# Row maxima of two key chunks from a difference matmul, a ReLU and one combined VectorE operation, with a deeper pipeline for the probabilities, in an attention and soft-MoE block

## The chip, the core and the metric

The kernel runs on one core of a Trainium2 chip. The time is device microseconds of one execution, the median of several runs. One execution is also profiled; its rows are quoted below. Engines: PE (TensorE), PEld (its weight loads), DVE (VectorE), ACT (ScalarE), POOL (GpSimd), SP (SyncE, which issues the DMAs here).

## What is computed

A transformer block with adaptive layer norm on x of shape (2, 2048, 512): causal attention with 16 query heads of width 32 over 4 key and value heads, then a soft mixture of 16 experts. The change is in the attention, cut here to what matters:

```python
q = q * cos + rotate_half(q) * sin
k = k * cos + rotate_half(k) * sin
attn = jnp.einsum('bikgd,bjkd->bkgij', qg, k) * scale
attn = jnp.where(causal, attn, jnp.finfo(dt).min)
p = jax.nn.softmax(attn.astype(jnp.float32), axis=-1).astype(dt)
out = jnp.einsum('bkgij,bjkd->bikgd', p, v).reshape(b, t, H * D)
```

b is 2, t is 2048. The softmax subtracts each query row's maximum, and the kernel computes that maximum in a pass of its own.

## The kernel before

Everything runs in a loop over the two batches, each in four phases that end with a barrier of all engines (end_phase): preparation, projections with attention, output projection with layer norm, and the mixture. In attention the five engines run five hand-written programs that meet at semaphores; each engine works in the order of its program.

Attention goes head by head, 16 per batch, each in 20 units (score_units): a unit is two key tiles of 128 against up to 512 queries, that is 1024, 896 or 384 columns of probabilities. For a unit u: PE makes the transposed scores in one of two PSUM pairs (scores, L1588, masks L1591); ACT takes the exponential into one of four float32 buffers p32 (L819), after PE has finished with that buffer (a wait on pv_done); p_hi, the upper half of each word, is read in place as bfloat16; p_lo = p32 - p_hi is made by POOL or DVE, as the list ON_POOL says (L667, L1186; 7 of 10 units on POOL while there are maxima to take, 2 of 5 in the last two heads); PE multiplies both parts by the values (values, L1610), LAG = 2 steps behind the scores. After a head ACT evacuates the sums (L808), DVE makes the reciprocal (L1174), POOL normalises in two steps (L652, L655). After four heads, in the steps 9 to 17 of the next head, DVE splits the four outputs into two float16 parts (L1205, L1208), and PE and ACT turn them (L1562, L801). A head in which this happens is called a splitting head below.

The row maxima of a head are taken two heads ahead, interleaved with these steps. Max unit (i, p) is query tile i against the key chunk p of 512: PE multiplies query rows by key rows into one of three PSUM banks, 5, 6 and 7 (score_rows, L1546, mask L1549), and DVE reduces it into row_max (take_maximum, L1164). There are 40 such units per head, two per step, for 14 heads of a batch. All users of the three banks stand in one list (maxima_ring), and before an item PE waits until the item three places earlier has been read (ring_free). At the end of a head DVE reduces its four chunk maxima to one row (L1170), PE turns it, ACT copies it, and a DMA writes it as one more row of q_stack.

Ahead of attention the projections come chunk by chunk: PE (L1537), DVE with bias and rotary factors (L1155, L1156), POOL's sum (L627), ACT's high half and POOL's low half (L644), then SP stores both halves to memory and loads them back as stacked rows of q_stack and k_stack (stack_chunk). The first two heads' maxima are taken there (L1220). After the last chunk SP loads x for the residual (x_st), then in every head the row of maxima (maxima_stored).

On PE one step of attention is: scores of unit u + 2, the max units of the step, values of unit u - LAG.

## Time and profile before

| | |
|---|---|
| time, median of 3 runs | 2986.91 us (2979.48 to 2987.01) |
| profiled execution | 2987.28 us, span 2985.5 us |
| busy: PE | 2483.4 us (83%) |
| busy: DVE | 1865.8 us (62%) |
| busy: POOL | 1336.3 us (45%) |
| busy: ACT | 1278.8 us (43%) |

The page cuts the span in 40 slices of 75 us. Each digit is the busy share in tenths, and PEclk is TensorE's granted clock (9: full, 2.4 GHz). Attention is in slices 5 to 11 and 24 to 30.

```profile
PE   6578888888735999999966888888874499999998
DVE  3548999999685333333636789899977633333363
ACT  1131656655625444443212265656562534444321
POOL 0035888888662000004732489888875300000374
PEclk9579999999876999999987999999997599999999
```

In the rows further below, a line of a group of instructions reads: line, engine, operation, output<-input, shapes, xcount | busy us, mean ns of one | idle us of the engine just before them, and what ended it. A row of the timeline reads: start us, us, engine, line, operation, output<-input, shapes, xcount [idle before <-what ended it]. A row of the windows reads: stretch, us, then busy us and (xcount) of PE, PEld, DVE, ACT and POOL, then granted clock, DMA share, GB/s.

### The profile page before, as it was taken

Reading aid. Unit: us, or ns where it says so; the run is one execution under the profiler, and the core shown is the slowest. Engines: PE = TensorE matmul, PEld = TensorE weight load, DVE = VectorE, ACT = ScalarE, POOL = GpSimd, SP = SyncE. Lnnn points to the kernel's source line nnn. Section 1 sums busy time; section 2 is a strip of 40 time slices with the busy share of each in tenths; the row PEclk is TensorE's granted clock in tenths of the full one; section 3 lists DMA queues with packets and bytes.
Section 4 is the critical chain, followed back from the end, with each engine's and each line's share of the span. In section 5 each row is a group of like instructions: output and inputs, shape, how many; then the busy total and the mean of one; then the engine's idle time right before and its main releaser. Section 6 shows DMA issues by size and latency. Waiting matters only on the chain.

```text
span 2985.5 us, 57990 instructions
## 1 busy us (share of the span) xinstructions
PE 2483.4 (83%) x20992; PEld 1424.3 (48%) x21016; DVE 1865.8 (62%) x2802; ACT 1278.8 (43%) x1834; POOL 1336.3 (45%) x880
## 2 busy tenths in 40 slices
PE   6578888888735999999966888888874499999998
PEld 3434555555512555554433355555552255555544
DVE  3548999999685333333636789899977633333363
ACT  1131656655625444443212265656562534444321
POOL 0035888888662000004732489888875300000374
PEclk9579999999876999999987999999997599999999
DMA  4222000000010122223432210000001022221343
GB/s 172 95 94 91 14 13 18 7 2 2 5 64 31 65 75 75 74 75 99 150 117 88 75 48 13 13 13 2 2 2 67 13 80 75 75 75 68 93 137 114
DMA packets 110845, 178.32 MB, mean 60 GB/s; under 512 B 15813, under 2 KB 61894, under 8 KB 108774
## 3 DMA queue, kind: packets, MB, share of 16 engines
q1 hardware_dynamic: 110278, 170.38, 17.4%
q8 instruction: 178, 2.92, 0.4%
q10 hardware_dynamic: 288, 4.19, 0.3%
q14 instruction: 101, 0.83, 0.1%
HBM read 109.39 MB, written 65.01 MB: 58 GB/s over the span
## 4 chain that ended last, share of the span: by engine, by line
PE 47%; POOL 25%; issue 15%; DVE 7%; ACT 2%; DMA 1%; DVEq 1%; POOLq 0%; SPq 0%; ACTq 0%
POOL p_lo L667 19%; PE ps L1704 11%; PE ps L1727 11%; PE ps L1768 4%; PE ps L1771 4%; PE ps L1769 4%; PE ps L1717 2%; PE ps L1537 2%; PE ps L1677 1%; PE ps L1474 1%; POOL xf L690 1%; PE ps L1745 1%; PE ps L1546 1%; POOL cos L652 1%; PE ps L1751 1%
## 5 line engine op out<-in xcount | busy, mean ns | idle before, releaser
L667 POOL TENSOR_TENSOR p_lo<-p 128x1024 f16<-128x1024 f32 (+2 forms) x424 | 777.1, 1855 | 172.8 <-ACT p L819 171.2
L819 ACT ACTIVATE p<-ps 128x1024 f32<-128x1024 f32 (+2 forms) x640 | 569.5, 895 | 334.3 <-PE ps L1610 330.9
L1164 DVE TENSOR_REDUCE row_max<-ps 128x1 f32<-128x512 f32 (+2 forms) x1120 | 610.2, 599 | 76.2 <-PE ps L1549 44.8
L727 POOL TENSOR_TENSOR o_th<-o_th,token_max 128x512 f32<-128x512 f32 x128 | 189.2, 1504 | 932.1 <-ACT token_max L964 838.1
L1546 PE MATMUL ps<-k_stack,q_stack 96*128 96x512 f16 (+3 forms) x1280 | 391.9, 358 | 88.9 <-DVE row_max L1164 67.9
L1610 PE MATMUL ps<-v_stack,p 128*128 128x65 f16 x4352 | 365.4, 197 | 48.1 <-POOL p_lo L667 46.9
L1588 PE MATMUL ps<-q_stack,k_stack 97*128 97x512 f16 (+3 forms) x1280 | 373.2, 362 | 35.5 <-ACT p L819 30.2
L1610 PEld LDWEIGHTS ps<-v_stack,p 128*128 128x128 bf16 x4352 | 316.5, 100 | 106.0 <-POOL p_lo L667 65.1
L1610 PE MATMUL ps<-v_stack,p_lo 128*128 128x65 f16 x4352 | 364.0, 197 | 0.0
L1704 PE MATMUL ps<-xn_th,mu_ring 128*128 128x512 f16 x1024 | 327.2, 387 | 11.9 <-ACT o_th L914 7.6
L1186 DVE TENSOR_TENSOR p_lo<-p 128x1024 f16<-128x1024 f32 (+1 forms) x216 | 313.8, 1458 | 29.5 <-ACT p L819 29.5
L1354 DVE TENSOR_REDUCE half_max<-l_st 128x1 f32<-128x1024 f32 x64 | 78.1, 1220 | 398.0 <-ACT l_st L909 398.0
L1727 PE MATMUL ps<-xln_h,o_tl 128*128 128x512 f16 x1024 | 320.2, 379 | 0.0
L1610 PEld LDWEIGHTS ps<-v_stack,p_lo 128*128 128x128 f16 x4352 | 302.9, 100 | 21.6 <-issue 4.0
L1546 PEld LDWEIGHTS ps<-k_stack,q_stack 96*128 96x128 f16 x1280 | 121.6, 99 | 268.5 <-DVE row_max L1164 152.8
L1424 DVE TENSOR_TENSOR o_tl<-o_th 128x512 f16<-128x512 f32 x128 | 162.5, 1281 | 93.8 <-ACT o_th L944 84.0
L1704 PE MATMUL ps<-xn_tl,mu_ring 128*128 128x512 f16 x512 | 198.1, 387 | 0.0
L1727 PE MATMUL ps<-xln_l,o_tl 128*128 128x512 f16 x512 | 194.1, 379 | 0.0
L1769 PE MATMUL ps<-so_l,o_th 128*128 128x512 f16 x512 | 193.9, 379 | 0.0
L1768 PE MATMUL ps<-so_h,o_th 128*128 128x512 f16 x512 | 193.7, 378 | 0.0
L1771 PE MATMUL ps<-so_h,o_tl 128*128 128x512 f16 x512 | 192.9, 377 | 0.0
L944 ACT ACTIVATE o_th<-o_th 128x512 f32<-128x512 f32 x128 | 79.0, 628 | 231.4 <-POOL o_th L727 231.4
...
## 6 DMA issues: line engine op xcount, KB each, us to landing
...
o_th<-logits_scratch SPq DMA_DIRECT2D x128, 256.0 KB, 3.0
...
q_stack<-qk_scratch SPq DMA_DIRECT2D x96, 128.0 KB, 2.8
...
```

The lines of the kernel that those rows point to most:

```text
L667: pool.tensor_tensor(p_lo[:, u % 4, 0:w], p32[:, u % 4, 0:w], p_hi[:, u % 4, 0:w], ALU.subtract).then_inc(lo_pool, 1)
L819: act.activation(p32[:, u % 4, 0:w], scores_of(u, w), ACT.Exp, scale=SM_SCALE).then_inc(exp_done, 1)
L1164: dve.reduce_max(row_max[:, (w // NA + AHEAD) % 2, i, p:p + 1], ps[:, RING_BANK["unit", w], 0:cols], AX.X).then_inc(a_max, 1)
L1186: dve.tensor_tensor(p_lo[:, u % 4, 0:w], p32[:, u % 4, 0:w], p_hi[:, u % 4, 0:w], ALU.subtract).then_inc(lo_dve, 1)
L1546: mm = pe.matmul(ps[:, bank, 0:w], q_stack[0:SROWS, g % 2, h, i * P:(i + 1) * P], k_stack[0:SROWS, g, p * BANK:p * BANK + w], start=True, ...
L1588: mm = pe.matmul(ps[:, bank, col:col + QC - q0], k_stack[:, g, kt * P:(kt + 1) * P], q_stack[:, g % 2, h, j * QC + q0:(j + 1) * QC], start ...
L1610: mm = pe.matmul(ps[:, 4, qt * VW:(qt + 1) * VW], part[:, u % 4, at:at + P], v_stack[:, g, kt, :], start=(kt == 0 and qt == 0 and part is ...
L1704: mm = pe.matmul(ps[:, q, :], mu_ring[:, t % 3, left, k, :], right[:, k, q * BANK:(q + 1) * BANK], start=(m == 0), stop=(m == 3 * KT - 1))
L1727: mm = pe.matmul(ps[:, 6, :], num_t[:, r, left, a, :], (xln_h, xln_l)[right][:, a, :], start=(a == 0 and left == right), stop=(a == NT - 1 ...
L1768: pe.matmul(ps[:, t % NB, :], c_hi[:, r, at], so_h[:, e, :], start=(e == 0), stop=False)
L1769: pe.matmul(ps[:, t % NB, :], c_hi[:, r, at], so_l[:, e, :], start=False, stop=False)
L1771: pe.matmul(ps[:, t % NB, :], c_lo[:, r, at], so_h[:, e, :], start=False, stop=(e == E - 1))
```

## The change

For most pairs of neighbouring key chunks, one max unit now covers both (12 pairs and 16 single units per head, max_units). The projections also make the difference of the two key chunks of each pair, split in halves like the keys, stored to memory and loaded as d_stack into space that the projections have left. For a pair (i, p) PE multiplies the query rows once by the first chunk's keys, as before, and once, a step earlier, by the key difference (score_gains, an item "diff" of the ring). ACT takes the Relu of the latter as float16 (gain_of), that is by how much the second chunk's score exceeds the first's. DVE then adds it to the first chunk's scores and takes the maximum in one instruction. The ring still has 40 such items per head; the units are spread over the 20 steps by a list of costs (MAX_STEP).

Besides, LAG goes from 2 to 3, a fifth buffer for p32 and p_lo is put where x_t was (UR = 5), 13 of 20 units' p_lo are on POOL in place of 14, and the load of x is cut in two, the second half after attention, since the fifth buffer lies where its data go.

```diff
-LAG = 2
+LAG = 3
+UR = 5
...
+        paired = [p for p in (0, 2) if p + 1 <= i // 4 and (p + 1 < i // 4 or i % 4 >= 2)]
...
+MAX_COST = [BANK if pair else min((i + 1) * P - p * BANK, BANK) + P // 2 for i, p, pair in MAX_UNITS]
+MAX_STEP = [sum(MAX_COST[:m]) * NU // sum(MAX_COST) for m in range(NA)]
...
-ON_POOL = [(u % 10 not in (2, 5, 8) if u < (H - AHEAD) * NU else u % 5 in (1, 3)) for u in range(UT)]
+ON_POOL = [(u % 20 not in (1, 4, 7, 10, 13, 16, 19) if u < (H - AHEAD) * NU else u % 5 in (1, 3)) for u in range(UT)]
...
-            at[u] += [("unit", n * NA + m) for m in range(k * NA // NU, (k + 1) * NA // NU)]
+            at[u] += [("diff", n * NQ + PAIRS_BEFORE[m]) for m in range(NA) if MAX_STEP[m] == k + 1 and MAX_UNITS[m][2]]
+            at[u] += [("unit", n * NA + m) for m in range(NA) if MAX_STEP[m] == k]
...
+        p32_r = [p32[:, r] for r in range(4)] + [spare[:, 0:4 * BANK].bitcast(F32)]
...
+                        sp.wait_ge(kd_lo, b * 2 + c // 2 + 1)
+                        load(kd_dram[c // 2].rearrange("a p t -> p a t"), d_halves[:, c // 2], st_kd)
...
-                load(x_st, x[b].rearrange("(t p) d -> p t d", p=P), ld_xr)
+                sp.wait_ge(st_kd, (b + 1) * 32)
+                sp.wait_ge(pj_sb, (b + 1) * NPJ)
+                for pair in range(2):
+                    for row, part in enumerate((0, 0, 1)):
+                        src = kd_dram[pair, part].rearrange("(h p) t -> p h t", p=DH)
+                        load(d_stack[pair][0][row * DH:(row + 1) * DH], src[:, 0:3], ld_kd)
+                        load(d_stack[pair][1][row * DH:(row + 1) * DH], src[:, 3:4], ld_kd)
+                load(x_st[:, 0:HT], x[b, 0:HT * P].rearrange("(t p) d -> p t d", p=P), ld_xr[0])
...
                 end_phase(sp, b, 1)
+                load(x_st[:, HT:NT], x[b, HT * P:T].rearrange("(t p) d -> p t d", p=P), ld_xr[1])
...
+                def difference(r):
+                    t0, t1 = (turned[:, T_SLOT[2 * r + a]] for a in range(2))
+                    pool.wait_ge(pj_sum, b * NCK + 2 * r + 2)
+                    pool.tensor_tensor(t1[:, 512:1024], t1[:, 0:512], t0[:, 0:512], ALU.subtract).then_inc(kd_sum, 1)
...
+                def gain_of(d, bank):
+                    act.wait_ge(a_diff, b * NDIFF + d + 1)
+                    if d >= 3:
+                        act.wait_ge(a_max, b * NM + pair_unit(d - 3) + 1)
+                    act.activation(gain[:, d % 3, :], ps[:, bank, :], ACT.Relu).then_inc(a_gain, 1)
...
-                        act.activation(p32[:, u % 4, 0:w], scores_of(u, w), ACT.Exp, scale=SM_SCALE).then_inc(exp_done, 1)
+                        act.activation(p32_r[u % UR][:, 0:w], scores_of(u, w), ACT.Exp, scale=SM_SCALE).then_inc(exp_done, 1)
...
                                 outputs_quarter(i // 4, i % 4, RING_BANK[kind, i])
+                            elif kind == "diff":
+                                gain_of(i, RING_BANK[kind, i])
...
+                    if pair:
+                        d = w // NA * NQ + PAIRS_BEFORE[w % NA]
+                        dve.wait_ge(a_gain, b * NDIFF + d + 1)
+                        settle(dve)
+                        dve.tensor_tensor_reduce(gain[:, d % 3, :], ps[:, RING_BANK["unit", w], :], gain[:, d % 3, :], 1.0, -3e38, ALU.add, ALU.max,
+                                                 row_max[:, (w // NA + AHEAD) % 2, i, p:p + 1]).then_inc(a_max, 1)
+                        return
...
+                def score_gains(g, h, i, p, bank):
+                    three, one = d_stack[p // 2]
+                    keys = three[:, g] if g < 3 else one[:, 0]
+                    diagonal = p + 1 == i // 4
+                    mm = pe.matmul(ps[:, bank, :], q_stack[0:SROWS, g % 2, h, i * P:(i + 1) * P], keys, start=True, stop=not diagonal)
+                    if diagonal:
+                        for a in range(i % 4, 4):
+                            mm = pe.matmul(ps[:, bank, a * P:(a + 1) * P], identb[:, :], (mask_qk if a == i % 4 else mask_all)[:, :],
+                                           start=False, stop=(a == 3))
...
+                    elif held and held[0] == "diff":
+                        pe.wait_ge(a_gain, b * NDIFF + held[1] + 1)
...
+                                if i == 0:
+                                    pe.wait_ge(ld_kd, (b + 1) * (12 * 16))
+                                ring_free((kind, i))
+                                score_gains(n // G, n % G, *MAX_UNITS[pair_unit(i) % NA][0:2], RING_BANK[kind, i]).then_inc(a_diff, 1)
```

## Rows read from the trace of the kernel before

**Rows 1.** The chain that ended last, by line, share of the span

```profile
POOL p_lo L667 19%; PE ps L1704 11%; PE ps L1727 11%; PE ps L1768 4%; PE ps L1771 4%; PE ps L1769 4%; PE ps L1717 2%; PE ps L1537 2%; PE ps L1677 1%; PE ps L1474 1%; POOL xf L690 1%; PE ps L1745 1%; PE ps L1546 1%; POOL cos L652 1%; PE ps L1751 1%
```

**Rows 2.** Windows: ordinary head, splitting head, the one behind it, one without maxima

```profile
385.80:416.90 31.10, 27.22 (x390) 17.73 (x387) 29.46 (x48) 19.02 (x25) 27.78 (x17) 1.00 0.05 15
416.90:455.10 38.20, 31.98 (x413) 20.75 (x409) 35.21 (x50) 22.54 (x29) 28.20 (x16) 0.91 0.05 13
455.10:487.90 32.80, 29.08 (x395) 19.01 (x394) 29.30 (x49) 19.04 (x26) 28.32 (x18) 0.95 0.05 14
760.50:787.40 26.90, 20.64 (x328) 14.68 (x328) 17.71 (x14) 18.10 (x24) 18.95 (x10) 0.94 0.01 2
```

**Rows 3.** Groups by line: maxima of the whole span; by form, of one head

```profile
L1164 DVE TENSOR_REDUCE row_max<-ps 128x1 f32<-128x512 f32 (+2 forms) x1120 | 610.2, 599 | 76.2 <-PE ps L1549 44.8
...
L1164 DVE TENSOR_REDUCE row_max<-ps 128x1 f32<-128x512 f32 x28 | 18.0, 678 | 0.3 <-PE ps L1546 0.2
```

**Rows 4.** Timeline of DVE and POOL, subtractions beside each other and alone

```profile
396.00 2.10 DVE L1186 TENSOR_TENSOR p_lo<-p 128x1024 f16<-128x1024 f32 x1
395.12 1.89 POOL L667 TENSOR_TENSOR p_lo<-p 128x1024 f16<-128x1024 f32 x1
2194.08 1.23 DVE L1186 TENSOR_TENSOR p_lo<-p 128x1024 f16<-128x1024 f32 x1 [0.79 <-ACT p L819]
2194.18 4.73 POOL L667 TENSOR_TENSOR p_lo<-p 128x1024 f16<-128x1024 f32 x2
415.18 2.46 POOL L667 TENSOR_TENSOR p_lo<-p 128x896 f16<-128x896 f32 x2
451.56 1.08 DVE L1186 TENSOR_TENSOR p_lo<-p 128x896 f16<-128x896 f32 x1
809.83 1.28 POOL L652 TENSOR_TENSOR sin<-sin 128x512 f32<-128x512 f32 x1 [2.13 <-DVE o_rec L1174]
394.11 1.06 POOL L655 TENSOR_TENSOR o_sb<-cos,o_rec 128x512 f32<-128x512 f32 x1
```

**Rows 5.** Line L1299 (duration ns min/median/max); timeline: one of it beside POOL

```profile
L1299 DVE TENSOR_TENSOR xn_tl<-ps,xn_th x32: 675/691/692, 911.7 to 2370.8; 128x512 f16<-128x512 f32 x32
...
914.50 0.68 DVE L1299 TENSOR_TENSOR xn_tl<-ps,xn_th 128x512 f16<-128x512 f32 x1
914.44 1.16 POOL L695 TENSOR_TENSOR xln_l<-xf,xln_h 128x512 f16<-128x512 f32 x1 [1.07 <-ACT xln_h L857]
```

**Rows 6.** Groups: exponentials, copies of 512; who waited for L1164 (us, times)

```profile
L819 ACT ACTIVATE p<-ps 128x1024 f32<-128x1024 f32 (+2 forms) x640 | 569.5, 895 | 334.3 <-PE ps L1610 330.9
...
L919 ACT ACTIVATE o_tl<-ps 128x512 f16<-128x512 f32 x128 | 72.9, 596 | 101.2 <-PE ps L1717 101.2
...
  PEld ps L1546: 152.8, 223
```

**Rows 7.** Windows in a splitting head; timeline: a split alone, at the batch's end

```profile
436.00:440.00 4.00, 1.79 (x18) 1.02 (x17) 4.00 (x4) 1.80 (x2) 4.00 (x2) 0.86 0.00 0
440.00:444.00 4.00, 3.64 (x26) 2.04 (x24) 3.21 (x5) 1.48 (x2) 2.03 (x2) 0.50 0.02 6
...
812.27 1.23 DVE L1205 CAST w_h<-w_l 128x2048 f16<-128x2048 f32 x1 [2.53 <-POOL w_l L655]
```

**Rows 8.** Timeline of PE, SP, POOL; DMA issues (KB, us to landing); POOL's sums

```profile
297.20 0.54 PE L1546 MATMUL ps<-k_stack,q_stack 96*128 96x512 f16 x2
291.30 0.39 SPq L405 DMA_DIRECT2D xn_tl<-in_L_attn_x_dram  x1
...
k_stack<-qk_scratch SPq DMA_DIRECT2D x24, 128.0 KB, 3.3
xn_tl<-in_L_attn_x_dram SPq DMA_DIRECT2D x2, 2048.0 KB, 8.1
...
835.58 1.15 POOL L684 TENSOR_TENSOR xf<-xn_th,xn_tl 128x512 f32<-128x512 f32 x1 [0.57 <-DVE xn_th L1238]
...
L627 POOL TENSOR_TENSOR o_th<-o_th 128x512 f32<-128x512 f32 x40 | 50.5, 1263 | 116.4 <-DVE o_th L1156 116.4
```

More of the change, by code:

```diff
@@ L70, with max_units @@
 LAST = [max(k for k, u in enumerate(UNITS) if u[0] == j) for j in range(4)]
-MAX_UNITS = [(i, p) for i in range(NT) for p in range(i // 4 + 1)]
+def max_units():
+    units = []
+    for i in range(NT):
+        paired = [p for p in (0, 2) if p + 1 <= i // 4 and (p + 1 < i // 4 or i % 4 >= 2)]
+        for p in range(i // 4 + 1):
+            if p in paired:
+                units.append((i, p, True))
+            elif p - 1 not in paired:
+                units.append((i, p, False))
+    return units
+MAX_UNITS = max_units()
 NA = len(MAX_UNITS)
+MAX_COST = [BANK if pair else min((i + 1) * P - p * BANK, BANK) + P // 2 for i, p, pair in MAX_UNITS]
+PAIRS_BEFORE = [sum(pair for _, _, pair in MAX_UNITS[:m]) for m in range(NA + 1)]
+NQ = PAIRS_BEFORE[NA]
+MAX_STEP = [sum(MAX_COST[:m]) * NU // sum(MAX_COST) for m in range(NA)]
 AHEAD = 2
 UT = H * NU
-ON_POOL = [(u % 10 not in (2, 5, 8) if u < (H - AHEAD) * NU else u % 5 in (1, 3)) for u in range(UT)]
+ON_POOL = [(u % 20 not in (1, 4, 7, 10, 13, 16, 19) if u < (H - AHEAD) * NU else u % 5 in (1, 3)) for u in range(UT)]
 POOL_BEFORE = [sum(ON_POOL[:u]) for u in range(UT + 1)]
@@ L110, with pair_unit @@
 NM = (H - AHEAD) * NA
+NDIFF = (H - AHEAD) * NQ
+PAIR_UNITS = [m for m in range(NA) if MAX_UNITS[m][2]]
+def pair_unit(d):
+    return d // NQ * NA + PAIR_UNITS[d % NQ]
 ROW_STEP = 1
@@ L255, in program @@
         neg_max = sb("neg_max", [P, NT], FP16, ctx)
+        gain = sb("gain", [P, 3, BANK], FP16, ctx)
         max_t = sb("max_t", [NT, P], FP16, ctx)
@@ L313, in program @@
         ctx.close()
-        ld_c, ld_small, ld_wmod, ld_mu, ld_x, ld_w, ld_xr, ld_parts, st_parts = (
-            sem(n) for n in ("ld_c", "ld_small", "ld_wmod", "ld_mu", "ld_x", "ld_w", "ld_xr", "ld_parts", "st_parts"))
+        ld_c, ld_small, ld_wmod, ld_mu, ld_x, ld_w, ld_parts, st_parts = (
+            sem(n) for n in ("ld_c", "ld_small", "ld_wmod", "ld_mu", "ld_x", "ld_w", "ld_parts", "st_parts"))
+        ld_xr = [sem(f"ld_xr_{r}") for r in range(2)]
         ld_b2, b2_clear, b2_split = sem("ld_b2"), sem("b2_clear"), sem("b2_split")
@@ L338, in program @@
             sem(n) for n in ("pj_ps", "pj_sb", "pj_sum", "pj_hi", "pj_lo"))
+        kd_sum, kd_hi, kd_lo, st_kd, ld_kd, a_diff, a_gain = (sem(n) for n in ("kd_sum", "kd_hi", "kd_lo", "st_kd", "ld_kd", "a_diff", "a_gain"))
         first_ps, first_max = sem("first_ps"), sem("first_max")
@@ L674, in _ @@
                     add_turned(n + 1)
+                    if n in (0, 2):
+                        difference(n // 2)
+                    elif n in (1, 3):
+                        low_difference(n // 2)
                     low_halves(n)
@@ L1607, in values @@
                         for qt in range(q0 // P, 4):
-                            for part in (p_hi, p_lo):
-                                mm = pe.matmul(ps[:, 4, qt * VW:(qt + 1) * VW], part[:, u % 4, at:at + P], v_stack[:, g, kt, :],
-                                               start=(kt == 0 and qt == 0 and part is p_hi),
-                                               stop=(kt == 4 * j + 3 and part is p_lo), skip_group_check=True)
+                            for part in (p_hi_r[u % UR], p_lo_r[u % UR]):
+                                mm = pe.matmul(ps[:, 4, qt * VW:(qt + 1) * VW], part[:, at:at + P], v_stack[:, g, kt, :],
+                                               start=(kt == 0 and qt == 0 and part is p_hi_r[u % UR]),
+                                               stop=(kt == 4 * j + 3 and part is p_lo_r[u % UR]), skip_group_check=True)
                             at += P
```

48 lines of the change are left out of this document (39 added, 9 removed).

## The prediction

> **What bounds the kernel now.** I read the chain of waits first: one line holds 19% of the span, POOL's p_lo, the subtraction that makes the low halves of the probabilities, and no other has more than 11% [rows 1]. It runs only in attention, so the next view is busy time per head. I cut the stretches at the instruction that closes each head's maxima (L1170). An ordinary head takes 31.1 us: DVE is busy 29.5, POOL 27.8, PE 27.2, ACT 19.0; a head in which outputs are split and turned takes 38.2, the one behind it 32.8 [rows 2]. DVE looks like the bound, and three quarters of its time are row maxima, 610.2 us in 28 heads, 21.8 each [rows 3]. By that reading the change, which takes maxima off DVE, would bring much.
>
> But DVE and POOL are not independent. A p_lo of 1024 columns needs 1.23 us on DVE and 1.89 on POOL when the other is quiet [rows 4]. When DVE's comes during POOL's (POOL from 395.12 to 397.01, DVE issued at 396.00), DVE's takes 2.10 and ends 1.09 after POOL's end. When POOL's pair comes 0.1 us behind DVE's at 2194.08, the two take 4.73, not 3.78 [rows 4]. One waits for the whole of the other. The Trainium skill (SBUF — State Buffer, section "Who interferes with whom") states this as an exclusive lock between a VectorE instruction with two SBUF inputs and a GpSimd one that reads SBUF. That rule speaks against the change: work taken from POOL and given to DVE stays on the same port, and the rows agree with it.
>
> So I add up what an ordinary head needs one after another. The 20 subtractions are 12 of 1024, 4 of 896 and 4 of 384 columns. Alone, POOL takes 1.89 for the first and 2.46 for an 896 and a 384 together; DVE takes 1.23, 1.08 and, by the same 0.15 per 128 columns, 0.48 [rows 4]. By the list of units POOL has 8, 3 and 3 (22.5), DVE 4, 1 and 1 (6.5), and POOL's two normalising steps read SBUF too (1.28 and 1.06, 2.3). Sum 31.3 us, for a head of 31.1: the port is full. The sum can exceed the head since an instruction that waits has its start-up behind it: POOL's pair at 2194.18 ended 3.60 after DVE's end, 0.18 less than two alone.
>
> **The row maxima.** Before: 40 reductions per head, 28 of 512 columns (18.0 us, 0.64 each) and 12 narrower (the other 3.8) [rows 3]. After: 16 single ones, 6 of 512 columns and 10 of the 12 narrower, 6 x 0.64 + 10 x 0.32 = 7.0 us, and 12 pairs. The combined operation isn't in the trace. Nearest is L1299, PSUM and f16 SBUF in, f16 out, 512 columns: 691 ns [rows 5]. Lower bound: the plain reduction's 0.64. Upper: 0.69 and one more small instruction for the extra result, as long as a narrow reduction's 0.32: 1.01. I take 0.75, as L1299 is nearest: 9.0 us per head (7.7 to 12.1). DVE is relieved by 21.8 - 16.0 = 5.8 us (2.7 to 7.1). The Trainium skill (VectorE: DVE Perf Modes, section "Two Vector instructions with no wait between them") counts an operation that also writes an accumulator as two instructions; no DVE row of this trace shows one.
>
> Does the pair hold the port? It has one input in PSUM. L1299 has the same kinds, and at 914.50 it took 0.68 in the middle of a POOL subtraction (914.44 to 915.60), as long as its median [rows 5]. I take no port time; the other answer is a rival.
>
> **The split of p_lo.** POOL goes from 14 to 13 units, DVE from 6 to 7, of 1024, 896 and 384 columns: POOL 9, 2, 2 (21.9), DVE 3, 2, 2 (6.8), normalising 2.3. Sum 31.0 against 31.3: -0.3 us. The port has hardly less to do.
>
> **What a relieved DVE brings.** The trace has such a head: in the last two of a batch there are no maxima. One takes 26.9 us with DVE busy 17.7 [rows 2]. Its port sum is POOL 5, 1, 2 (12.7), DVE 7, 3, 2 (12.8) and 2.3, that is 27.8: it runs at 0.967 of its sum where the ordinary head runs at 31.1/31.3 = 0.99. So an ordinary head after: 31.0 x 0.967 = 30.0, 1.1 less. Bounds: nothing, if the gap moves to another wait; 2.6 at most, if all 14 changes of hand hide 0.18 and POOL never waits (31.0 - 2.5 = 28.5).
>
> **LAG 3 and five buffers.** ACT's exponentials wait 334 us in the whole span, 0.5 each, nearly all for PE's values to give back a probability buffer [rows 6]. With both numbers one larger, the exponential of u still waits for the values that PE issues two steps earlier, but those are of a unit one step older, so p_lo has a step (some 1.5 us) more. That evens out the waits and adds nothing to the port; its worth is in the 1.1 above. In a splitting head normalising comes one step nearer to the split (L1205), which waits for it; behind that stand DVE's p_lo and maxima, and PE's ring waits for these: 0 to 3 us in 3 heads a batch. I charge 0.5.
>
> **Scalar work and PE.** 12 Relu of 512 columns at 0.60 (L919, same shape from PSUM [rows 6]): 7.2 us per head, ACT from 19.0 to 26.2 of 30. They fall into the 0.5 us that ACT waits for PE in each of 20 steps, hence hidden; uncovered they would add up to 7.2. PE: a head's columns (scores 19456, maxima 19456, values 272 x 65) grow by 512 with the wider differences and masks, 1% of 27.2: 0.2 us, beside the port.
>
> **The other heads.** A splitting head (3 a batch) is 7.1 longer than an ordinary one. The split adds some 3.7 to the port (a CAST of 2048 columns, 1.23 alone [rows 7], and a subtraction as long as two p_lo of 1024); the rest, 3.4, goes with PE, which stood 2.2 of 4 us behind DVE and then had a granted clock of 0.50 (1.2 GHz) [rows 7]. With DVE 6 us lighter I expect most of that rest back and the ordinary 1.1, and subtract the 0.5 above: 3.5 less (0 to 6). The head behind (3): 1.9 less (0 to 4), as its excess of 1.7 goes with a clock of 0.95 [rows 2]. Ordinary heads, 7 a batch. First head: 1.1 less, but PE's first difference matmul, in ring step 4 (297.20), waits for 12 new loads that SP can issue only from 291.30; at 0.39 each and 3.3 to land they end at 299.3 [rows 8]. I charge 2.0 (0 to 3). Behind them on SP stand the x load and max_t, not needed before the next head.
>
> **Outside attention.** POOL's two subtractions and two low halves (1.16 each, as a 512-column step in [rows 5]) and ACT's two copies in the projections lie where POOL waits for DVE, 116 us in 40 steps [rows 8]: 0, at worst 4.6 per batch. SP's store of the differences waits for low halves that POOL writes ahead of those of the chunk that SP waits for anyway. The mask that POOL fills and PE's wait for it belong to the set-up: 0. The second half of x is now loaded after attention: 4 us, half of 8.1; the residual that reads it comes behind eight others of 1.15 [rows 8]: hidden. mu and w1 stand behind it on SP and are read much later.
>
> **Sum.** Per batch 7 x 1.1 + 3 x 3.5 + 3 x 1.9 + 1.1 - 2.0 + 0.5 for the last two heads (deeper buffers) = 23.5; two batches 47 us. From the profiled execution's 2987.3 that is 2940; the median of the runs is 2986.9, the same. Best: 7 x 2.6 + 3 x 6 + 3 x 4 + 2 = 50 a batch, 2887.
>
> **Rivals.**
> 1. The gain chain starves PE (slower). A difference keeps one of three PSUM banks until ACT, in order behind an exponential, has made its Relu; the pair waits for that, and PE's ring for both. PE's weight loads already waited 153 us for maxima [rows 6]. [...] Once in every head, with nothing gained: 28 x 3.4 = 95, 3082; in every third, 3019. [...] Against: ACT keeps 4 us free per head and the difference is issued a step ahead.
> 2. The combined operation holds the port: (31.0 + 9.0) x 0.967 = 38.7 per head, 7.6 more in 28 heads, 3200. [rows 5] speak against.
> 3. DVE was the bound and the port is not: PE's 27.4 is late next, 28 x 3.7 = 104, 2883. [rows 4] speak against.
> 4. It doesn't do what it says: the waits move from DVE to ACT and PE, and the head stays at 31.1: 2987 within 9 us.
>
> **Chances.** Forecast 0.61, rival 1 0.16, rival 2 0.04, rival 3 0.08, rival 4 0.11. A measurement tells some 0.3% (9 us) from no change. Faster 0.61 + 0.08 less 0.01 for the forecast's weak end, 0.68; same 0.12; slower 0.20. The range takes the best case and the lighter half of rival 1: 2885 to 3010.
>
> **What would show it.** Right: L1186 and L667 together with the normalising steps still fill an ordinary head of about 30 us; DVE's busy time falls to some 25 to 27 of it, POOL keeps 26 to 28; the pair takes 0.7 to 0.9 us, with POOL undisturbed by it; ACT's idle time before p shrinks; the clock in splitting heads dips less. Wrong: heads near 27 us with POOL waiting for nothing (rival 3), L667 longer though DVE has fewer maxima (rival 2), PE waiting for Relu at L1546's place and a clock below 1.00 in ordinary heads (rival 1).

## The result and the profile after

The changed kernel takes 2971.07 us (median of 5 runs, 2967.9 to 2971.9) against 2986.91 before: a ratio of 0.9952, 95% interval 0.9937 to 0.9968. It is 16 us faster, where 47 were forecast. The profiled execution's span is 2970.1 us.

The page of the changed kernel, busy time, the chain by line and the groups that answer to [rows 1, 3, 5, 6] (p_lo is now L737 on POOL and L1283 on DVE, the pair L1258, single maxima L1261, the Relu L875, exp L905):

```profile
PE 2487.5 (84%) x21048; PEld 1427.3 (48%) x21072; DVE 1769.9 (60%) x2830; ACT 1441.5 (49%) x2174; POOL 1348.8 (45%) x861
...
POOL p_lo L737 18%; PE ps L1822 11%; PE ps L1845 11%; PE ps L1886 4%; PE ps L1889 4%; PE ps L1887 4%; PE ps L1835 2%; PE ps L1634 2%; POOL x_t L737 2%; PE ps L1795 1%; PE ps L1571 1%; POOL xf L765 1%; PE ps L1863 1%; PE ps L1869 1%; DVE row_max L1317 1%
...
L737 POOL TENSOR_TENSOR p_lo<-p 128x1024 f16<-128x1024 f32 (+2 forms) x340 | 618.5, 1834 | 136.2 <-ACT p L905 136.2
...
L905 ACT ACTIVATE p<-ps 128x1024 f32<-128x1024 f32 (+2 forms) x512 | 465.5, 911 | 112.8 <-PE ps L1721 103.4
...
L1258 DVE CUSTOM_DVE_ANT_0 gain<-ps,gain 128x512 f16<-128x512 f32 x336 | 227.9, 685 | 98.8 <-PE ps L1643 91.2
...
L875 ACT ACTIVATE gain<-ps 128x512 f16<-128x512 f32 x336 | 200.1, 604 | 27.5 <-PE ps L1657 18.0
```

The chain still goes through POOL's p_lo: 18% and 2% more under the fifth buffer's name x_t, after 19%. The pair costs what L1299 of [rows 5] costs (0.685 us for 0.69), the Relu 0.60 us.

The windows of the changed kernel that answer to [rows 2] (start:end and length in us, busy us and instructions of PE, PEld, DVE, ACT, POOL, granted clock, DMA share, GB/s), cut at the instruction that closes a head's maxima: first head, an ordinary, a splitting one and the one behind it:

```profile
287.00:325.70 38.70, 32.04 (x365) 19.54 (x366) 25.07 (x49) 27.81 (x40) 28.65 (x17) 0.87 0.24 73
...
325.70:356.40 30.70, 27.78 (x391) 18.13 (x389) 26.43 (x50) 24.75 (x37) 28.51 (x16) 1.00 0.05 15
418.00:455.00 37.00, 31.30 (x418) 20.88 (x417) 30.40 (x51) 27.99 (x41) 28.25 (x16) 0.95 0.04 13
455.00:485.90 30.90, 27.98 (x392) 18.34 (x391) 26.38 (x49) 24.77 (x38) 28.71 (x16) 1.00 0.05 15
```

By heads, first batch, before minus after, beside the forecast's terms:

| heads of a batch | forecast, us | measured, us |
|---|---|---|
| 7 ordinary | 7 x 1.1 = 7.7 | 1.8 (five at 0.5 to 0.7, one 0.2, one -1.0) |
| 3 splitting | 3 x 3.5 = 10.5 | 1.2 + 0.7 + 2.0 = 3.9 |
| 3 that took 32.6 to 32.8 before (behind the first and two splitting ones) | 5.7 | 1.9 + 1.9 + 1.5 = 5.3 |
| first | 1.1 - 2.0 = -0.9 | -1.9 |
| sum | 23.0 | 9.1 |

The second batch gives 8.5 likewise; outside these heads the kernel takes 2.2 us more, as the profiled span falls by 15.4. Of the 13.9 us missed in the first batch, 12.5 lie in ordinary and splitting heads.

Where did VectorE's relief go? Its groups in an ordinary head, before (519.2 to 550.3):

```profile
L1164 DVE TENSOR_REDUCE row_max<-ps 128x1 f32<-128x512 f32 (+3 forms) x40 | 21.7, 599 | 1.6 <-PE ps L1549 1.2 <-PE ps L1546 0.2
L1186 DVE TENSOR_TENSOR p_lo<-p 128x1024 f16<-128x1024 f32 (+2 forms) x6 | 8.4, 1406 | 0.0
```

and after (485.9 to 516.6):

```profile
L1283 DVE TENSOR_TENSOR p_lo<-p 128x1024 f16<-128x1024 f32 (+2 forms) x5 | 9.3, 1869 | 0.0
L1258 DVE CUSTOM_DVE_ANT_0 gain<-ps,gain 128x512 f16<-128x512 f32 x12 | 8.1, 684 | 3.0 <-PE ps L1643 2.9
L1261 DVE TENSOR_REDUCE row_max<-ps 128x1 f32<-128x512 f32 (+3 forms) x16 | 7.7, 499 | 1.1 <-PE ps L1643 0.7 <-PE ps L1646 0.4
L1283 DVE TENSOR_TENSOR x_t<-x_t 128x896 f16<-128x896 f32 (+1 forms) x2 | 2.5, 1235 | 0.0
L1258 DVE DVE_READ_ACCUMULATOR2_ANT row_max<- 128x1 f32 x12 | 1.0, 80 | 0.0
```

The maxima fell from 21.7 to 8.1 + 7.7 + 1.0 = 16.8 us, near the 5.8 that was worked out. But p_lo on VectorE rose from 8.4 to 9.3 + 2.5 = 11.8: seven of them, and each waits longer for GpSimd. And the waits of that head (engine and line, for whom: us, times, longest):

```profile
PEld ps L1643 <- DVE row_max L1261: 3.3, 4, 1.4
...
POOL p_lo L737 <- ACT p L905: 2.6, 4, 1.1
ACT p L905 <- PE ps L1721: 2.5, 4, 1.2
PE ps L1643 <- DVE row_max L1261: 1.9, 2, 1.1
```

GpSimd waits for exp, exp for PE's values, PE for a maximum on VectorE. This circle is read from the rows; what closes it the experiments had to tell.

The circle was there before the change. The ordinary head of the kernel before (519.2 to 550.3) has

```profile
PEld ps L1546 <- DVE row_max L1164: 5.1, 8, 1.0
POOL p_lo L667 <- ACT p L819: 3.2, 3, 2.4
```

GpSimd waited 3.2 us of it for exp. Added up from the starts and ends in the traces, neither an operation of GpSimd nor a p_lo of VectorE runs for 1.4 of the 31.1 us before, and for 1.2 of 30.7 after. So the port that the prediction took for full had a gap, and the change closed 0.3 us of it.

### The profile page after: what moved, and what is told of

Its sections match the earlier page's. It is cut to its first block, busy times and chain, and to the rows that moved or that the text cites. A ratio compares the mean times of both kernels' runs of the same rounds, so it can differ in the third digit from the quotient of the medians.

```text
span 2970.1 us, 59513 instructions
## 1 busy us (share of the span) xinstructions
PE 2487.5 (84%) x21048; PEld 1427.3 (48%) x21072; DVE 1769.9 (60%) x2830; ACT 1441.5 (49%) x2174; POOL 1348.8 (45%) x861
## 4 chain that ended last, share of the span: by engine, by line
PE 46%; POOL 24%; issue 18%; DVE 6%; ACT 2%; DMA 2%; DVEq 1%; SPq 0%; POOLq 0%; ACTq 0%
POOL p_lo L737 18%; PE ps L1822 11%; PE ps L1845 11%; PE ps L1886 4%; PE ps L1889 4%; PE ps L1887 4%; PE ps L1835 2%; PE ps L1634 2%; POOL x_t L737 2%; PE ps L1795 1%; PE ps L1571 1%; POOL xf L765 1%; PE ps L1863 1%; PE ps L1869 1%; DVE row_max L1317 1%
## 5 line engine op out<-in xcount | busy, mean ns | idle before, releaser
L737 POOL TENSOR_TENSOR p_lo<-p 128x1024 f16<-128x1024 f32 (+2 forms) x340 | 618.5, 1834 | 136.2 <-ACT p L905 136.2
L905 ACT ACTIVATE p<-ps 128x1024 f32<-128x1024 f32 (+2 forms) x512 | 465.5, 911 | 112.8 <-PE ps L1721 103.4
L1699 PE MATMUL ps<-q_stack,k_stack 97*128 97x512 f16 (+3 forms) x1280 | 374.3, 363 | 44.3 <-ACT p L905 32.4
L1643 PE MATMUL ps<-k_stack,q_stack 96*128 96x512 f16 (+3 forms) x944 | 298.0, 349 | 82.5 <-DVE row_max L1261 63.4
L1822 PE MATMUL ps<-xn_th,mu_ring 128*128 128x512 f16 x1024 | 325.3, 385 | 11.8 <-ACT o_th L1004 7.6
L1283 DVE TENSOR_TENSOR p_lo<-p 128x1024 f16<-128x1024 f32 (+2 forms) x172 | 304.1, 1771 | 12.0 <-ACT p L905 11.9
L1721 PE MATMUL ps<-v_stack,p 128*128 128x65 f16 x3520 | 290.6, 196 | 13.9 <-POOL p_lo L737 13.3
L1721 PE MATMUL ps<-v_stack,p_lo 128*128 128x65 f16 x3520 | 289.4, 195 | 0.0
L1258 DVE CUSTOM_DVE_ANT_0 gain<-ps,gain 128x512 f16<-128x512 f32 x336 | 227.9, 685 | 98.8 <-PE ps L1643 91.2
L1721 PEld LDWEIGHTS ps<-v_stack,p 128*128 128x128 bf16 x3520 | 254.4, 99 | 55.1 <-issue 17.1
L1261 DVE TENSOR_REDUCE row_max<-ps 128x1 f32<-128x128 f32 x448 | 216.2, 500 | 57.0 <-PE ps L1646 29.9
L875 ACT ACTIVATE gain<-ps 128x512 f16<-128x512 f32 x336 | 200.1, 604 | 27.5 <-PE ps L1657 18.0
```

What stands on the lines that cost most here:

```text
L737: pool.tensor_tensor(p_lo_r[u % UR][:, 0:w], p32_r[u % UR][:, 0:w], p_hi_r[u % UR][:, 0:w], ALU.subtract).then_inc(lo_pool, 1)
L905: act.activation(p32_r[u % UR][:, 0:w], scores_of(u, w), ACT.Exp, scale=SM_SCALE).then_inc(exp_done, 1)
L1258: dve.tensor_tensor_reduce(gain[:, d % 3, :], ps[:, RING_BANK["unit", w], :], gain[:, d % 3, :], 1.0, -3e38, ALU.add, ALU.max, row_max[:, ...
L1283: dve.tensor_tensor(p_lo_r[u % UR][:, 0:w], p32_r[u % UR][:, 0:w], p_hi_r[u % UR][:, 0:w], ALU.subtract).then_inc(lo_dve, 1)
L1643: mm = pe.matmul(ps[:, bank, 0:w], q_stack[0:SROWS, g % 2, h, i * P:(i + 1) * P], k_stack[0:SROWS, g, p * BANK:p * BANK + w], start=True, ...
L1699: mm = pe.matmul(ps[:, bank, col:col + QC - q0], k_stack[:, g, kt * P:(kt + 1) * P], q_stack[:, g % 2, h, j * QC + q0:(j + 1) * QC], start ...
```

## Experiments

Theory A is the prediction's: p_lo on VectorE and GpSimd's operations exclude each other and fill a head. Rival B: VectorE's maxima are the bound. Rival C: the chain of PE, Relu and maxima is.

**1. Lighter maxima in the kernel before** (h1_half_maxima).

```diff
-ps[:, RING_BANK["unit", w], 0:cols]
+ps[:, RING_BANK["unit", w], 0:cols if p == i // 4 else cols // 2]
```

> The kernel before, with each 512-column maximum that has no diagonal (24 of a head's 40) taken over its first half only, so that VectorE is some 24 x 0.27 = 6.4 us a head lighter, as with the change, while matmuls, ScalarE, GpSimd and buffers stay as they were (the wrong maxima are made safe by a factor in the copy of the maxima's row; the result is not the reference's). If p_lo on VectorE and GpSimd's operations, which exclude each other, fill the head (31.3 us of 31.1 by [rows 4, 5]), the ordinary head stays above 30 us and the kernel at 2950 to 2985 us. If VectorE's maxima were the bound, heads fall by 3 us or more: 28 x 3 = 84, near 2900 us.

Measured: 2950.31 us, 0.9884 (0.9869 to 0.9899). Windows of an ordinary and a splitting head:

```profile
479.70:510.60 30.90, 27.04 (x389) 17.80 (x387) 26.45 (x49) 19.03 (x26) 28.13 (x17) 1.00 0.05 16
...
413.10:448.80 35.70, 31.04 (x420) 20.11 (x418) 29.09 (x50) 22.53 (x30) 29.67 (x17) 0.95 0.04 13
```

The ordinary head loses 0.2 us, not 3: B falls as a bound by itself, and with it rival 3. Its maxima fell from 21.7 to 15.6 us, but the same six p_lo rose from 8.4 to 11.4: VectorE came to them earlier and stood longer for GpSimd. The splitting heads of the batch lose 2.5, 3.1 and 3.7. A VectorE lighter by as much as the change makes it, with nothing else, is worth twice what the whole change is worth.

**2. A lighter GpSimd in the changed kernel** (h2_half_pool_lo).

```diff
-pool.tensor_tensor(p_lo_r[u % UR][:, 0:w], p32_r[u % UR][:, 0:w], ...
+pool.tensor_tensor(p_lo_r[u % UR][:, 0:HALF[w]], p32_r[u % UR][:, 0:HALF[w]], ...
```

> The changed kernel, with GpSimd's p_lo on half its columns (the low parts of the other half are replaced by those of the first in the values' matmuls, so all matmuls remain; the result is not the reference's). 13 units a head at 1.83 us become about 0.95, 11 us a head off what GpSimd and VectorE exclude each other over. If that exclusion bounds the changed kernel, ordinary heads fall from 30.7 to PE's 27 to 28 us and splitting heads by more: 28 x 3 = 84 or more, 2870 to 2890 us. If the changed kernel is bound by the chain of PE, Relu and maxima instead, heads stay above 30 us: 2955 to 2971 us.

Measured: 2878.94 us, 0.9651 (0.9635 to 0.9667). An ordinary head:

```profile
469.50:497.80 28.30, 27.37 (x390) 18.16 (x388) 22.40 (x50) 24.44 (x37) 17.23 (x16) 1.00 0.06 17
```

PE is now busy 27.4 of 28.3 us. With p_lo cheap the chain of PE, Relu and maxima runs at PE's pace, so C as a bound by itself (rival 1) falls. Of the changed kernel's 30.7 us, 2.4 hang on the two engines' subtractions. This run lightens GpSimd and the exclusion together, so it can't tell A from a GpSimd that is full by itself. The exclusion is seen in the changed kernel's trace: 96 subtractions of 1024 columns that VectorE took up during an operation of GpSimd all ended 1.08 us after that operation's end; the 16 others took 1.22 us.

**3. The parts of the change.** The fifth buffer and the values three units behind, without the pair and with the old shares (h3_buffers_only: `paired = []` in max_units, the old ring order and `u % 10 not in (2, 5, 8)`):

> The changed kernel without its combined operation: five buffers and the values three units behind, but every maximum taken chunk by chunk, VectorE's and GpSimd's shares of p_lo and the ring's order those of the kernel before, no difference of keys and none of its loads. If the exclusion of p_lo and GpSimd is the bound, the sum per head is that of before and one more unit of slack only takes part of PE's 0.76 us wait per ordinary head for GpSimd's p_lo: 2970 to 2987 us, 2982 taken. If PE's distance behind the scores was what bound it, most of the change's gain is here: 2965 to 2972 us.

Measured: 2965.18 us, 0.9933 (0.992 to 0.9947), more than I gave it and more than the whole change. The other way round, pair and shares with four buffers (h4_pair_only: `LAG = 2`, `UR = 4`):

> The changed kernel with four buffers and the values two units behind, as before; everything else of the change stays. If the gain comes from VectorE's relief, it stays: 2968 to 2976 us. If it came from the fifth buffer, the time goes back to the 2987 us of before or above, since the combined operation's chain (scores, Relu, sum) then eats the slack.

Measured: 2975.73 us, 0.9967 (0.9955 to 0.9979). Two parts that bring 21 and 10 us bring 16 together. An ordinary and a splitting head with buffers alone:

```profile
484.10:515.60 31.50, 27.29 (x392) 17.86 (x389) 29.62 (x49) 19.06 (x25) 28.25 (x17) 1.00 0.05 15
...
547.00:583.00 36.00, 30.59 (x414) 20.35 (x411) 32.51 (x50) 22.53 (x29) 28.99 (x16) 0.95 0.01 2
```

With the pair alone an ordinary head takes 30.8 us. The buffers help where a burst comes (splitting heads 36.0 for 38.2) and cost the ordinary head 0.4. The third part is left, the shares of p_lo. Taken back alone (h6_old_shares):

```diff
-u % 20 not in (1, 4, 7, 10, 13, 16, 19)
+u % 10 not in (2, 5, 8)
```

> The changed kernel with the shares of p_lo as before (VectorE takes 6 of 20 units, at steps 2, 5, 8, 12, 15, 18, and GpSimd 14); everything else of the change stays. In the changed kernel a p_lo of VectorE at step 10 lies between the two split operations of steps 9 and 10, and VectorE is busy with the three for 8.8 us on end, so that PE stands 2.8 us for a maximum. If that place of the unit is what kept the splitting heads at 37 to 38 us, they fall to the 35 to 36 us of the kernel with half maxima: 6 x 2 = 12 us, while ordinary heads get 0.3 us longer by the share (22 x 0.3 = 7): 2963 to 2969 us. If it is the exclusion's sum alone that counts, the unit given back to GpSimd costs 28 x 0.6 = 17 us: 2988.

Measured: 2948.97 us, 0.9873 (0.9856 to 0.989), 22 us under the changed kernel, but neither for the reason nor in the place I gave. Windows, ordinary and splitting:

```profile
480.20:509.70 29.50, 27.93 (x390) 18.16 (x388) 25.33 (x48) 24.41 (x37) 29.25 (x17) 1.00 0.06 16
413.00:450.60 37.60, 33.46 (x421) 21.54 (x420) 29.66 (x50) 28.08 (x41) 32.65 (x19) 0.91 0.04 13
```

Splitting heads stay at 37.6 us; ordinary ones fall by 1.2, though GpSimd has a unit more. The waits of that head:

```profile
ACT p L905 <- PE ps L1721: 3.7, 4, 1.5
...
PEld ps L1643 <- DVE row_max L1261: 0.6, 1, 0.6
...
PE ps L1721 <- POOL p_lo L737: 0.5, 1, 0.5
```

PE hardly waits for L1261 any more. GpSimd is busy 29.25 of 29.5 us, and for all but 0.1 us of them either GpSimd or a p_lo of VectorE is running. Here the exclusion does fill the head. The shares alone on the kernel before (m3_before_seven):

> The kernel before with the change's shares alone (VectorE 7 of 20 units of p_lo). By the reading that VectorE's own order is late with seven (each p_lo keeps it 1.5 to 1.8 us, waiting included), and VectorE is at 29.5 of 31.1 us already, an ordinary head grows by 1 to 1.8 us: 28 x 1.4 = 39, 3010 to 3040 us. By the sum of the exclusion, which falls by 0.3 us with seven, it stays or falls: 2975 to 2987.

Measured: 3000.76 us, 1.0045 (1.0031 to 1.0059), with an ordinary head of

```profile
487.90:519.70 31.80, 27.33 (x388) 17.78 (x385) 29.54 (x50) 18.91 (x25) 27.64 (x16) 1.00 0.05 15
```

The seventh unit costs 14 us on the kernel before (0.7 us a head, less than I expected) and 22 us with the rest of the change. This part is the loss.

**4. How many units, and why the seventh costs.** Seven at other steps, none between the splits (h7_seven_gap: steps 2, 5, 8, 12, 14, 16, 19), and eight (h8_eight_gap: 1, 3, 5, 8, 12, 14, 16, 19):

> The changed kernel with seven units on VectorE as in the change, but at steps 2, 5, 8, 12, 14, 16, 19, so that none lies between the splits. By the place of the unit: splitting heads 35 to 36 us, ordinary heads as in the change, 6 x 2 = 12 us off: 2957 to 2961 us. If the splitting heads are long for the combined operations' own chain (a Relu and a sum per pair over a ring of three banks), they stay at 37 to 38 us: 2969 to 2973.

> The changed kernel with eight units on VectorE, at steps 1, 3, 5, 8, 12, 14, 16, 19. One unit of 1024 columns costs GpSimd 1.83 us and VectorE 1.05 us when neither is blocked. If their exclusion bounds the ordinary heads, each falls by 0.7 us against seven units: 28 x 0.7 = 20 us, 2937 to 2942 with the splitting heads' gain. If VectorE's order (maxima behind a blocked p_lo) now bounds them, an eighth blocked unit gives nothing or costs: 2957 to 2975.

Measured: 2976.23 us, 0.9975 (0.9962 to 0.9989), and 2973.64, 0.9961 (0.9948 to 0.9975). With seven at other steps ordinary heads stay at 30.8 us; splitting heads take 37.4 to 37.8 us in the first batch and 35.5 to 36.2 in the second, where the heads behind them take 32.4 to 32.7 in exchange. So the place of the unit at step 10 is not the loss. Then five (j2_five: steps 2, 5, 12, 15, 18):

> The changed kernel with five of 20 units of p_lo on VectorE (steps 2, 5, 12, 15, 18), GpSimd 15. With six, GpSimd is idle only 0.08 us in most ordinary heads of 29.6 us, with seven it waits 2.6 us a head for ScalarE's exp. If six is the point where the exclusion of the two engines bounds the head, a unit more on GpSimd adds about 0.8 us to it (1.83 against 1.05 us): 28 x 0.8 = 22, 2965 to 2975 us, and ordinary heads of 30.2 to 30.6 us with GpSimd never idle. If a unit on VectorE simply costs more than one on GpSimd, five is better than six by what six is better than seven: about 2930.

Measured: 2974.61 us, 0.996 (0.9947 to 0.9974), as A has it. An ordinary head, GpSimd without a gap:

```profile
515.30:545.80 30.50, 28.00 (x391) 18.11 (x389) 23.60 (x48) 24.63 (x37) 30.25 (x18) 1.00 0.06 15
```

The 1.05 us that the last two expectations take for a unit on VectorE is low: the rows have 1.23 alone [rows 4] and 1.08 behind an operation of GpSimd. So six is the best of five to eight, as they were placed here. On the side of five the exclusion grows: 30.5 us against 29.5. On the side of seven something else does. Two runs say what. Lighter maxima with seven units (j3_seven_half_maxima; the four single maxima of 512 columns without a diagonal are halved too):

```diff
-dve.tensor_tensor_reduce(gain[:, d % 3, :], ps[:, RING_BANK["unit", w], :], ...
+dve.tensor_tensor_reduce(gain[:, d % 3, 0:BANK // 2], ps[:, RING_BANK["unit", w], 0:BANK // 2], ...
```

> The changed kernel, seven units on VectorE as in the change, with the combined operation over half its columns (256 of 512, 12 a head) and the 4 single maxima a head without a diagonal over half of theirs: some 16 x 0.27 = 4.3 us less of VectorE a head, nothing else changed (the wrong maxima are made safe by a factor in the copy of their row; the result is not the reference's). If with seven units VectorE's order is what bounds the heads (maxima late behind a p_lo that waits for GpSimd, PE waiting for them, GpSimd waiting for exp), ordinary heads fall from 30.7 to 29.6 or less: 2930 to 2945 us. If the exclusion's sum is larger with seven units, they stay above 30.4: 2960 to 2971.

Measured: 2940.23 us, 0.984 (0.9826 to 0.9853), an ordinary head of

```profile
478.30:507.50 29.20, 27.47 (x389) 18.05 (x388) 23.58 (x50) 24.75 (x38) 29.07 (x16) 1.00 0.06 16
```

And all the work, but a step's maxima ahead of that step's p_lo on VectorE (m4_seven_maxima_first, with the first head's cure of part 5):

```diff
+for kind, i in ITEMS_AT[u]:
+    if kind == "unit":
+        take_maximum(i)
 if not ON_POOL[u]:
     ...
-for kind, i in ITEMS_AT[u]:
-    if kind == "unit":
-        take_maximum(i)
```

> The changed kernel (seven units on VectorE) with the loads by pair, where VectorE takes a step's maxima ahead of that step's p_lo and not behind it. If a p_lo that waits for GpSimd keeps PE from its maxima, at least the maxima of the same step are now out of its way: ordinary heads fall from 30.7 towards the 29.1 us at which seven units fill the exclusion, 2930 to 2950. If only VectorE's total work counts, nothing changes: 2967; and if p_lo comes too late for the values by it, more than 2967.

Measured: 2949.37 us, 0.9871 (0.9856 to 0.9886), an ordinary head of

```profile
479.80:509.40 29.60, 27.99 (x389) 17.99 (x387) 26.70 (x51) 24.38 (x38) 28.42 (x16) 1.00 0.06 16
```

Both bring the head from 30.7 to 29.2 and 29.6 us with seven units. Less the time in which neither GpSimd nor a p_lo of VectorE runs, these heads are 29.1 and 29.3 us long, and the one with six units 29.5: the difference goes the way of the prediction's sums (31.0 against 31.3). What holds the changed kernel at 30.7 is VectorE's order at these steps: maxima queued behind a p_lo that stands for GpSimd. The new order has a price in splitting heads, which take 38.3 to 39.9 us with it and 37.1 to 38.2 in the changed kernel.

**5. The first head** (h5_loads_by_pair: one semaphore for the six loads of each pair of chunks).

```diff
-if i == 0:
-    pe.wait_ge(ld_kd, (b + 1) * (12 * 16))
+if i in FIRST_OF_PAIR:
+    pe.wait_ge(ld_kd[FIRST_OF_PAIR.index(i)], (b + 1) * (6 * 16))
```

The changed kernel's timeline (start, us, engine, line; idle before and its releaser in brackets) has the wait, and its windows the clock behind it:

```profile
300.37 0.39 PE L1654 MATMUL ps<-w_l,q_stack 96*128 96x512 f16 x1 [2.00 <-DMA x_t<-kd_scratch]
```

```profile
300.40:304.20 3.80, 3.80 (x23) 1.95 (x24) 0.49 (x2) 3.01 (x5) 0.65 (x1) 0.55 0.80 273
```

> The changed kernel with one semaphore for the six key difference loads of each pair of chunks, so that the first difference of keys waits for six loads of 0.43 us and not for twelve. In the changed kernel's trace PE stands 2.0 us there (298.37 to 300.37) and then has half its clock for about 4 us. If that is the price of the first head, it falls from 38.7 to 35 to 36.7 us, 4 to 7 us in both batches: 2964 to 2967 us. If the first head is longer for another reason (GpSimd's 12 further ps-free operations, the ring's new order), nothing changes: 2971.

Measured: 2966.8 us, 0.9923 (0.9905 to 0.9941), 4.3 us less, and a first head of 35.3 at a clock of 0.90 (36.5 in the second batch).

With the old shares as well (j1_shares_loads):

> Two edits of earlier runs together: the shares of p_lo as before (VectorE 6 of 20 units) and one semaphore for the six key difference loads of each pair of chunks. If they act in different places (all heads but the first; the first head), their gains add: 22 + 5 = 27 us under the changed kernel, 2944 us. If both shorten the same wait of the first head, 2949 stays.

Measured: 2940.07 us, 0.9842 (0.9829 to 0.9856), 31.0 us under the changed kernel, where the two gains, 22.1 and 4.3, add up to 26.4. Against h6 the first heads lose 1.9 and 1.8 us, and the first splitting head of each batch, for which the edit wasn't made, 1.9 and 2.0 (37.6 and 37.7 to 35.7, at a clock of 1.00 for 0.91). Is the fifth buffer still needed then (m2_six_four_buffers, `LAG = 2`, `UR = 4`)?

> The kernel with the shares as before and the loads by pair, with four buffers and the values two units behind. With seven units on VectorE the fifth buffer was worth 5 us (2975.7 against 2971). With six, PE waits for GpSimd's p_lo and not for maxima, so more distance should help more: if the distance is needed to keep GpSimd fed, ordinary heads go from 29.6 to 30.2 or more and the kernel to 2955 to 2965; if the exclusion alone bounds the heads, 2940 to 2945 stays.

Measured: 2943.52 us, 0.9851 (0.9838 to 0.9864). Ordinary heads do go from 29.6 to 30.5, but two of three splitting ones come out 2.1 to 2.4 us shorter (35.4) and the first head 1.1 (34.9), which takes back half of the loss; my total missed that.

**6. Splitting heads.** The changed kernel's timeline of VectorE and GpSimd in one, and what PE does after it:

```profile
432.61 1.46 DVE L1302 CAST w_h<-o_sb 128x2048 f16<-128x2048 f32 x1
...
432.95 2.87 POOL L737 TENSOR_TENSOR x_t<-x_t 128x1024 f16<-128x1024 f32 x1
433.99 2.77 DVE L1283 TENSOR_TENSOR p_lo<-p 128x896 f16<-128x896 f32 x1
...
437.29 0.61 PE L1643 MATMUL ps<-k_stack,q_stack 96*128 96x512 f16 x1 [2.82 <-DVE row_max L1261]
```

Beside the CAST GpSimd's subtraction takes 2.87 us for 1.89 and ends at 435.82; VectorE's p_lo ends 0.94 us later, the maximum stands behind it, and PE waits 2.82 us for that.

The splits in four pieces (j4_split_in_four, on j1: `SPLIT_STEPS = [9, 10, 11, 12]`, half of the rows each):

> The kernel with the shares as before and the loads by pair, and the two operations of an output split (2048 columns each, 2.0 and 2.9 us in the run with the old shares) as four of 1024 at steps 9 to 12, with turns unchanged, so that maxima can pass between them. If VectorE's stay at the two is what makes PE wait and lose half its clock (clock 0.52 and 0.63 in two windows of 4 us of the splitting head), splitting heads fall from 37.6 to 35 or 36 us: 6 x 2 = 12, 2932 us. If it is the exclusion's sum alone (34.5 us of port in 37.6), they stay: 2944.

Measured: 2939.93 us, 0.9839 (0.9825 to 0.9852): nothing, with all splitting heads at 37.9. The splits apart (m1_split_apart, on j1: `SPLIT_STEPS = [9, 13]`, `TURN_STEPS = [11, 13, 16, 18]`):

> The kernel with the shares as before and the loads by pair, and the second split operation (the subtraction) moved from step 9 + 1 to step 13, behind VectorE's p_lo of step 12, with the last two turns at steps 16 and 18. One splitting head of that kernel kept the full clock and took 35.7 us, the two others had 8 us at a lower one and took 37.6. If the two split operations in a row are what makes PE stand and lose its clock, all splitting heads take 35 to 36 us: 4 x 2 = 8 us, 2932. If the turns' own chain (turn on PE, ScalarE's copy, a ring bank held) is the cause, they stay: 2940.

Measured: 2938.25 us, 0.9837 (0.9824 to 0.9851). A splitting head:

```profile
410.00:446.20 36.20, 29.52 (x418) 19.62 (x415) 30.11 (x51) 27.48 (x40) 32.74 (x18) 1.00 0.05 13
```

All three splitting heads of the batch are at 36.2 to 36.3, but each head behind one takes 0.8 more. The total can't be told from j1's. What the lower clock costs, j1 shows by itself, in two splitting heads of one execution (410.9 to 446.6 and 535.3 to 573.0), each with the stretch in which PE is held up and the one after it:

```profile
410.90:446.60 35.70, 30.81 (x421) 19.93 (x419) 30.44 (x50) 27.97 (x41) 33.07 (x19) 1.00 0.05 13
...
432.00:436.00 4.00, 2.56 (x35) 1.59 (x35) 3.34 (x5) 1.55 (x3) 4.00 (x3) 1.00 0.01 4
436.00:440.00 4.00, 2.92 (x42) 1.95 (x39) 3.57 (x5) 3.62 (x6) 3.85 (x3) 1.00 0.00 0
...
535.30:573.00 37.70, 33.56 (x421) 21.67 (x419) 29.67 (x50) 28.08 (x41) 32.67 (x19) 0.91 0.01 2
...
556.00:560.00 4.00, 2.56 (x27) 1.55 (x26) 3.60 (x5) 1.26 (x2) 4.00 (x3) 0.83 0.00 0
560.00:564.00 4.00, 3.79 (x20) 1.71 (x19) 2.29 (x4) 3.44 (x5) 3.44 (x3) 0.50 0.03 6
```

With the half clock 37.7 us, without it 35.7: 2.0 us. Up to the fall the two heads run alike, with PE's waits at the same places and equally long. It is not a fixed price: in m1 the second splitting head, at a clock of 0.95 in the mean, takes 36.2 us like the first at 1.00, and in m2 the first takes 35.8 at 0.95 and the others 35.4 at 1.00.

**7. Do the cures add?** The order of part 4 and the splits apart, with six units (n1_six_first_apart) and with seven (n2_seven_first_apart, splits at 9 and 12):

> Shares as before (six units on VectorE), loads by pair, split operations at steps 9 and 13, and a step's maxima ahead of its p_lo. With six units GpSimd already had no idle time in ordinary heads (29.6 us), so the order should bring nothing there: 2936 to 2940 us if the exclusion is all that is left; below 2930 if VectorE's order still cost something with six.

> Seven units on VectorE as in the change, loads by pair, a step's maxima ahead of its p_lo, split operations at steps 9 and 12 instead of 9 and 10. The run without the last edit had splitting heads of 38 to 40 us; apart they should take 36 to 37: 6 x 2 = 12 us, 2937. If seven p_lo and two splits are simply too much for VectorE in such a head, it stays at 2949.

Measured: 3002.93 us, 1.0069 (1.0054 to 1.0085), slower than before, and 2943.46, 0.9859 (0.9844 to 0.9874). With seven the splits apart bring 6 us, half of what I expected. With six, an ordinary head of n1 is

```profile
491.70:524.10 32.40, 27.72 (x388) 18.20 (x389) 26.25 (x49) 24.64 (x37) 29.30 (x17) 1.00 0.05 15
```

2.8 us longer than in j1, by an order that saved 1.1 us with seven. In that head GpSimd waits 2.4 us for exp again, where it waits 0.2 in j1, and 0.7 for VectorE's reciprocal: the circle of the changed kernel is back. So the cure is one for those steps and not a rule; why it turns with six units is open.

The fastest are m1 (2938.25) and, within what can be told apart, j1 (2940.07) and j4, with n2 and m2 0.2% behind: the change with the old shares and the loads by pair, 1.6% under the kernel before and 1.1% under the changed one.

## Why the gain was a third of the forecast

**Right:** the exclusion. A p_lo that VectorE takes up during an operation of GpSimd ends 1.08 us after it, 96 times of 96. The Trainium skill (SBUF — State Buffer, section "Who interferes with whom") states such an exclusive lock for a VectorE instruction with two SBUF inputs and a GpSimd one that reads SBUF; these rows agree.

**Failed: "Sum 31.3 us, for a head of 31.1: the port is full."** In the kernel before it was not: GpSimd waited 3.2 us of that head for exp, and for 1.4 us neither engine had the port. The sum priced each operation by its duration alone. h6 has the same list of units, keeps the port busy throughout and takes 29.5 us, so the sum was some 1.8 us too large. What an ordinary head had to win was this gap, and two things held it open: lighter maxima alone bring 0.2 us (h1), the buffers alone cost 0.3 to 0.4 (h3), the pair with four buffers and the old shares brings 0.6 (m2), and with the fifth buffer 1.6 (h6). That the forecast's 30.0 lies near h6's 29.5 is luck: its factor 0.967 comes from a head with another mix. So is it that j1, with both cures, ends 47 us under the kernel before: its ordinary heads give more than their term and its splitting ones less.

**Right:** the prices of the new operations. The pair was taken at 0.75 us; it is 0.685 and an accumulator read of 0.08, 9.1 us a head for 9.0. The Trainium skill (VectorE: DVE Perf Modes, section "Two Vector instructions with no wait between them") counts an operation with an accumulator as two instructions; the trace now shows the second, 80 ns long. The pair holds no port: beside the one at 431.99,

```profile
431.10 1.89 POOL L737 TENSOR_TENSOR p_lo<-p 128x1024 f16<-128x1024 f32 x1
431.99 0.69 DVE L1258 CUSTOM_DVE_ANT_0 gain<-ps,gain 128x512 f16<-128x512 f32 x1 [0.64 <-PE ps L1643]
...
432.61 0.08 DVE L1258 DVE_READ_ACCUMULATOR2_ANT row_max<- 128x1 f32 x1
```

GpSimd's subtraction takes the 1.89 us of [rows 4]; 36 such in the trace, with a pair beside, take 1.89 to 1.90, as do 29 without. Rival 2 falls. The Relu are hidden, exp's wait for PE's values shrinks from 330.9 us [rows 6] to 127.2 (103.4 in the row above, 23.8 under the name x_t), as foreseen, and the three heads at 32.6 to 32.8 lose 1.9, 1.9 and 1.5 us for the 1.9 that were forecast.

**Failed: "So an ordinary head after: 31.0 x 0.967 = 30.0, 1.1 less."** It took the port's sum with seven units as the only bound, and counted for VectorE what the maxima give back but not what p_lo takes there. "DVE is relieved by 21.8 - 16.0 = 5.8 us" was right for the maxima (4.9 in the trace), but the section on the split of p_lo charged the seventh unit to the port alone. On VectorE it costs its whole stay, waiting for GpSimd included: seven took 11.8 us where six took 8.4 before and take 10.6 in h6, so that 29.5 us busy became 26.4, and in that order maxima stand behind them. The lower bound "nothing, if the gap moves to another wait" and rival 4 ("the waits move from DVE to ACT and PE") named what happened: PE waits for L1261, and 0.5 us is left of 1.1. With six units the same edit gives 29.5 us, 1.6 less.

**Failed: "With DVE 6 us lighter I expect most of that rest back", in splitting heads.** The three gave 3.9 us, not 10.5. PE stands 2.8 us; over five of the six such heads the clock is 0.95, where it was 0.87 to 0.91, but the stretch of half clock did not go. In h1 the same relief without the other edits gave 9.3 us in the three, close to forecast. So the step holds for a lighter VectorE alone. Which edit took it back isn't settled: neither the old shares (37.5 to 37.7 us) nor smaller pieces (37.9) gave it back, the unit's place did in one batch of two, the splits apart (36.2) did, and four buffers did with the old shares (35.4 to 35.8) but not with the change's (36.9 to 39.3).

**Mis-sized: "I charge 2.0", first head.** PE did stand 2.0 us. Left out was the half clock behind it, 0.55 for 3.8 us. Removing the wait brought 3.4 us in that head (38.7 to 35.3) and 2.1 in the second batch's.

**Mis-sized: the buffers.** I put their worth into the 1.1 us of the ordinary head. Alone they bring 21 us, nearly all of it in splitting heads and those behind, and make ordinary ones 0.3 us longer. With the pair and six units they take 1.0 us off these (30.5 in m2, 29.6 in j1).
